# Cross-attention and a ternary FFN on one core: the opening stages interleaved

## What was changed

The first load is now that of the three bias rows, then ctx, then Wk, Wq, Wv, Wo. TensorE no longer waits for all constants before its first turn, but for the f32 identity. The turns of Wq, Wv and Wo stand between the eight key projections, with the first normalisation beside them. The values are projected in five pieces: the tails (26 rows of each batch, now with the four batches interleaved) behind the turns of x, batch 0 behind the projection of q, batch 1 in the middle of the row maxima, batches 2 and 3 behind them. w1 and w2 are loaded, summed and rounded by quarters. ScalarE multiplies, adds the rounding constant and subtracts it again; VectorE only clips. w1 is rounded in slot -1 and turned in slot 0; w2 is summed and rounded in slot 0 and turned in slot 1, its copies to fp8 and the column sum on ScalarE. The f16 forms of both go to hqb instead of h; WvT goes to the place of w2T, and the high and low keys to hqb.

```diff
-            for i, W in enumerate((Wk, Wv, Wq, Wo)):
-                sp.dma_start(wnat[:, i], W.rearrange("(i p) k -> p i k", p=P)).then_inc(w_ld[i], 16)
-                if i == 0:
-                    sp.dma_start(ctxm, ctx_in[:, 0:P, :].rearrange("b p d -> p b d")).then_inc(ctx_ld, 16)
-                    sp.dma_start(ctxt, ctx_in[:, P:S, :].rearrange("b p d -> p b d")).then_inc(ctx_ld, 16)
             for i, b in enumerate((bo, bk, bv)):
                 sp.dma_start(osb[0:1, i, :], b.rearrange("(a d) -> a d", a=1)).then_inc(brow_in, 16)
+            sp.dma_start(ctxm, ctx_in[:, 0:P, :].rearrange("b p d -> p b d")).then_inc(ctx_ld, 16)
+            sp.dma_start(ctxt, ctx_in[:, P:S, :].rearrange("b p d -> p b d")).then_inc(ctx_ld, 16)
+            for i, W in enumerate((Wk, Wq, Wv, Wo)):
+                sp.dma_start(wnat[:, i], W.rearrange("(i p) k -> p i k", p=P)).then_inc(w_ld[i], 16)
...
+                sp.wait_ge(su_tp, 3 * KT + k * KT)
+                c = slice(k * CG, (k + 1) * CG)
+                sp.dma_start(w1nat[:, c], w1.rearrange("(c p) k -> p c k", p=P)[:, c]).then_inc(w_in[k], 16)
...
+                if s == -1:
+                    for q in k_out:
+                        sp.wait_ge(q, 64)
+                    sp.wait_ge(const_ok, CONSTS)
+                    fetch_kb(0)
+                    fetch_k(0)
+                    load_x(1, 1)
+                    sp.wait_ge(su_kvh, 2 * NG + 1)
+                    store_v(-1)
...
-            pe.wait_ge(const_ok, CONSTS)
+            pe.wait_ge(const_ok, 2)
...
+            for n in range(2 * KT, 3 * KT):
+                turn_weight(n)
+            pe.wait_ge(const_ok, CONSTS)
+            for u in range(2 * NG):
+                for n in turns_ahead(u):
+                    turn_weight(n)
+                if u == 0:
+                    pe.wait_ge(su_hi, 3 * KT)
+                    pe.wait_ge(su_lo, 3 * KT)
+                    pe.wait_ge(biaslo_in, 32)
+                    pe.wait_ge(bias_ok, 2)
+                if u >= 2:
+                    pe.wait_ge(su_kvl, u - 1)
+                k, half = divmod(u, 2)
+                cols = slice(half * PAIR, (half + 1) * PAIR)
+                terms = [(WkT[:, a, i, k * P:(k + 1) * P], ctxT[:, c, i, cols])
+                         for i in range(KT) for a, c in ((0, 0), (0, 1), (1, 0))]
+                terms.append((kvrow[:, 0, k * P:(k + 1) * P], onesh[0:2, 0:PAIR]))
+                split_products(A[2 + u % 2][:, 0:PAIR], terms).then_inc(su_kv, 1)
+            pe.wait_ge(su_hi, TURNS)
+            pe.wait_ge(su_lo, TURNS)
+            pe.wait_ge(su_kvl, 2 * NG)
+
+            V_TERMS = [(i, a, c) for i in range(KT) for a, c in ((0, 0), (0, 1), (1, 0))]
+
+            def v_tails():
+
+                for n, (i, a, c) in enumerate(V_TERMS):
+                    for bb in range(NBATCH):
+                        mm(A[4][bb * HD:bb * HD + S1, :], ctxT[:, c, i, bb * S + P:(bb + 1) * S], WvT[:, a, i, :],
+                           start=n == 0, stop=False, tile_position=(0, bb * HD))
+                for bb in range(NBATCH):
+                    r = mm(A[4][bb * HD:bb * HD + S1, :], onesh[0:2, 0:S1], kvrow[:, 1, :], start=False, stop=True,
+                           tile_position=(0, bb * HD))
+                r.then_inc(su_kv, 1)
+
+            def v_main(b):
+
+                if b >= 1:
+                    pe.wait_ge(su_kvh, 2 * NG + b)
+                terms = [(ctxT[:, c, i, b * S:b * S + P], WvT[:, a, i, :]) for i, a, c in V_TERMS]
+                terms.append((onesh[0:2, 0:P], kvrow[:, 1, :]))
+                split_products(A[4 + (b + 1) % 2], terms).then_inc(su_kv, 1)
...
+            def w1_turn(c):
+
+                pe.wait_ge(w_f16, c + 1)
                 if c == 0:
-                    pe.wait_ge(w_step, 9 * w + 8)
-                if w or c >= 2:
-                    pe.wait_ge(w_out, w * CT + c - 1)
+                    pe.wait_ge(w_scale, 1)
+                if c >= 2:
+                    pe.wait_ge(w_out, c - 1)
                 bank = halves(F[c % 2], 512)
                 for k in range(KT):
-                    src_ = w1tern[:, c, k * P:(k + 1) * P] if w == 0 else w2tern[:, k, c * P:(c + 1) * P]
-                    r = tp(bank[:, k * P:(k + 1) * P], src_, identh[:])
+                    r = tp(bank[:, k * P:(k + 1) * P], w1tern[:, c, k * P:(k + 1) * P], identh[:])
                 r.then_inc(w_tp, 1)
...
+            def w2_turn(c):
+
+                if c == 0:
+                    pe.wait_ge(w_f16, CT + KT)
+                if c < 2:
+                    pe.wait_ge(x2_ok, at(1, TT, c + 1))
                 else:
-                    for c in range(CT):
-                        r = mm(F[0][0:1, :], onesh[:, 0:1], w2T[:, c, :], start=c == 0, stop=c == CT - 1)
+                    pe.wait_ge(w_out, CT + c - 1)
+                bank = halves(A[4 + c % 2], 512)
+                for k in range(KT):
+                    r = tp(bank[:, k * P:(k + 1) * P], w2tern[:, k, c * P:(c + 1) * P], identh[:])
+                r.then_inc(w_tp, 1)
+
+            def w2_colsums():
+
+                pe.wait_ge(w_out, 2 * CT)
+                pe.wait_ge(x2_ok, at(1, TT, TT))
+                for c in range(CT):
+                    r = mm(F[1][0:1, :], onesh[:, 0:1], w2T[:, c, :], start=c == 0, stop=c == CT - 1)
                 r.then_inc(w_cs, 1)
...
+                    if s == 0 and 2 <= c < 10:
+                        w1_turn(2 * (c - 2))
+                        w1_turn(2 * (c - 2) + 1)
+                    if s == 0 and c == 10:
+                        w1_colsums()
...
+                if s == -1:
+                    v_tails()
+                if s == 0:
+                    w_sums(1)
                 for k in range(NG):
                     if do_q:
                         project_q(k)
                     if do_a and k == 1:
                         turn_o()
                 if s == -1:
-                    for k in range(CT):
-                        w_turn(0, k)
-                    w_colsums(0)
+                    w_sums(0)
+                    v_main(0)
...
+                if s == 1:
+                    for c in range(CT // 2):
+                        w2_turn(c)
...
+                if s == 1:
+                    for c in range(CT // 2, CT):
+                        w2_turn(c)
...
-                if s == 0:
-                    pe.wait_ge(x2_ok, TT)
                 for n in range(0 if s == NB - 1 else TT * NG):
                     if do_q:
                         query_scores(n // NG, n % NG)
-                    if s == 0:
-                        w_turn(1, n)
+                    if s == -1 and n == 7:
+                        v_main(1)
+                    if s == 1 and n == 4:
+                        w2_colsums()
...
+                if s == -1:
+                    v_main(2)
+                    v_main(3)
...
+            def w_round(w, i):
+
+                part = stage[:, i * 4 * D:(i + 1) * 4 * D]
+                act.wait_ge(w_scale, 3 * (w + 1))
+                copy(part, part, bias=ROUND, scale=mw[:, w, 2:3]).then_inc(w_add, 1)
+
+            def w1_half(c):
+
+                if c % CG == 0:
+                    act.wait_ge(w_clip, c // CG + 1)
+                if c == 0:
+                    act.wait_ge(biaslo_in, 32)
+                if c == CT // 2:
+                    for q in k_out:
+                        act.wait_ge(q, 64)
+                copy(w1tern[:, c, :], w1nat[:, c, :], bias=-ROUND).then_inc(w_f16, 1)
+
+            def w2_half(i):
+
+                if i == 0:
+                    act.wait_ge(w_tp, CT)
+                act.wait_ge(w_clip, KT + i + 1)
+                copy(w2tern[:, i, :], w2nat[:, i, :], bias=-ROUND).then_inc(w_f16, 1)
+
+            def w2_copy(c):
+
+                act.wait_ge(w_tp, CT + c + 1)
+                copy(w2T[:, c, :], halves(A[4 + c % 2], 512), saturate=False).then_inc(w_out, 1)
...
+                if s == -1:
+                    for u in range(2 * NG):
+                        for n in turns_ahead(u):
+                            weight_high(n)
+                        k_high(u)
+                        if u >= 6:
+                            normalise1(2 * (u - 6))
...
+                    if s == 0 and c < 8:
+                        w1_half(2 * c)
+                        w1_half(2 * c + 1)
...
+                if s == 0:
+                    for i in range(KT):
+                        w_round(1, i)
...
+                if s == -1:
+                    v_copy(0)
+                    w_round(0, 0)
+                    w_round(0, 1)
+                    v_copy(1)
+                    w_round(0, 2)
+                    w_round(0, 3)
+                if s == 0:
+                    for i in range(KT):
+                        w2_half(i)
+                if s == 1:
+                    for c in range(CT // 2):
+                        w2_copy(c)
...
+            def w_abssum(w, i):
+
```

(125 more changed lines are left out.)

204 lines of the change are left out of this document (84 added, 120 removed).

## What the kernel has to compute

```python
# x (4, 2048, 512), ctx (4, 154, 512), 16 heads of 32; FFN width 2048
x = x + attn(layernorm(x), ctx)                 # q = ln(x) Wq' + bq, k = ctx Wk' + bk, v = ctx Wv' + bv
#   scores / sqrt(32), key s masked where s > l (l, the row of x in its batch), softmax, @ v, @ Wo' + bo
h = bit_linear(layernorm(x), w1)
h = silu(depthwise_conv1d(h, conv_w, conv_b))   # 3 taps along l
x = x + bit_linear(h, w2)

def weight_quant(w):                            # per tensor
    scale = 1.0 / clip(mean(abs(w)), 1e-05)
    return clip(round(w * scale), -1, 1) / scale
def act_quant(x):                               # per row
    scale = 127.0 / clip(max(abs(x), axis=-1), 1e-05)
    return clip(round(x * scale), -128, 127) / scale
def bit_linear(x, w): return act_quant(x) @ weight_quant(w).T
```

## Where the time went without the edit

| | before |
|---|---|
| profiled execution, us | 1740.04 |
| its span in the trace, us | 1738.3 |
| TensorE busy | 1558.2 us (90%) |
| VectorE busy | 1433.3 us (82%) |
| ScalarE busy | 1028.6 us (59%) |
| GpSimd busy | 937.3 us (54%) |
| granted TensorE clock, mean | 0.95 |
| first score matmul of slot 0 starts at | 135.84 us |
| first exponential of slot 1 starts at | 250.00 us |
| first exponential of slot 2 starts at | 342.44 us |
| row maxima (DVE negm L1505), mean of one | 789 ns |

### Profiler output for the unedited kernel

How to read it: one execution, slowest core, us unless ns; L and a number is a source line. 1 busy time by engine, 2 the same in 40 slices (tenths; PEclk the granted TensorE clock), 3 DMA queues, 4 the chain that set the end, 5 groups by cost and what they waited for, 6 DMA issues and landing times.

```text
span 1738.3 us, 24605 instructions
## 1 busy us (share of the span) xinstructions
PE 1558.2 (90%) x9198; PEld 909.3 (52%) x9198; DVE 1433.3 (82%) x2217; ACT 1028.6 (59%) x1851; POOL 937.3 (54%) x774
## 2 busy tenths in 40 slices
PE   5978789799999999999999999999999999998875
PEld 3437446364646464555546464646555554646322
DVE  4485579789797979797988989797979798997887
ACT  3203138393948576675839393857667584939362
POOL 3000017475656484766747565757476675757453
PEclk9975879799999999999999999999999999999887
DMA  5551020202121030303130201103130303020000
GB/s 151 161 141 34 0 62 1 61 1 62 33 42 60 1 86 1 86 1 90 19 86 1 61 26 35 52 5 85 19 86 1 86 1 86 1 62 1 27 20 31
DMA packets 77558, 80.99 MB, mean 47 GB/s; under 512 B 29248, under 2 KB 55104, under 8 KB 76927
## 3 DMA queue, kind: packets, MB, share of 16 engines
q1 hardware_dynamic: 77439, 79.43, 16.9%
HBM read 34.55 MB, written 19.42 MB: 31 GB/s over the span
## 4 chain that ended last, share of the span: by engine, by line
DVE 38%; issue 22%; PE 16%; ACT 12%; POOL 10%; DMA 1%; SPq 0%; DVEq 0%; ACTq 0%; POOLq 0%
DVE negm L1505 9%; DVE h L1420 8%; POOL h L573 5%; ACT hqb L1022 5%; DVE gall L1345 5%; ACT pexp L1064 4%; POOL gall L571 4%; PE ps L598 3%; DVE qhl L1466 2%; PE ps L742 2%; PE ps L748 2%; DVE hl L1462 2%; DVE xr L1552 1%; PE ps L918 1%; DVE nw L1304 1%
## 5 line engine op out<-in xcount | busy, mean ns | idle before, releaser
L571 POOL TENSOR_TENSOR gall<-gall,cw 128x512 f32<-128x512 f32 x235 | 251.3, 1069 | 257.8 <-DVE h L1420 257.8
L573 POOL TENSOR_TENSOR h<-h,gall 128x512 f32<-128x512 f32 x235 | 329.9, 1404 | 18.4
L576 POOL TENSOR_TENSOR h<-h,r 128x512 f32<-128x512 f32 x240 | 306.4, 1324 | 43.9 <-DVE qb L1545 28.1
L1420 DVE SCALAR_TENSOR_TENSOR h<-gall,cw,h 128x512 f32<-128x512 f32 x256 | 258.6, 1015 | 63.6 <-ACT h L1083 63.6
L742 PEld LDWEIGHTS ps<-va,pexp 128*128 128x128 f32 x2048 | 268.4, 197 | 30.0 <-issue 10.9
L748 PE MATMUL ps<-xqT,w1T 128*128 128x512 f16 x1024 | 260.7, 383 | 17.9 <-DVE gall L1345 17.2
L1345 DVE SCALAR_TENSOR_TENSOR gall<-ps,bias,srow 128x512 f32<-128x512 f32 x256 | 190.1, 743 | 103.9 <-PE ps L748 79.1
L742 PE MATMUL ps<-va,pexp 128*128 128x33 f32 x2048 | 265.6, 275 | 0.0
L918 PE MATMUL ps<-w2T,hqb 128*128 128x512 fp8e4 x960 | 242.5, 381 | 0.0
L1022 ACT ACTIVATE hqb<-h 128x512 f16<-128x512 f32 x256 | 156.0, 669 | 126.0 <-PE ps L918 120.6
L1083 ACT ACTIVATE h<-gall,cb,cw 128x512 f32<-128x512 f32 x256 | 221.7, 866 | 8.5
(11 more groups left out here) (216 smaller groups left out, 2359.4 us busy)
## 6 DMA issues: line engine op xcount, KB each, us to landing
qs<-qhl SPq DMA_DIRECT2D x192, 128.0 KB, 2.6
xr<-in_x SPq DMA_DIRECT2D x16, 1024.0 KB, 5.6
out<-xr SPq DMA_DIRECT2D x64, 256.0 KB
h<-in_L_ffn_w SPq DMA_DIRECT2D x8, 1024.0 KB, 8.4
kst<-kh_scratch SPq DMA_DIRECT2D x32, 38.5 KB
h<-in_L_xattn_Wk SPq DMA_DIRECT2D x1, 1024.0 KB, 5.7
xr<-in_ctx SPq DMA_DIRECT2D x1, 1024.0 KB
h<-in_L_xattn_Wv SPq DMA_DIRECT2D x1, 1024.0 KB, 10.6
```

Source lines behind the costliest of these rows:

```text
L571: gp.tensor_tensor(right, right, cw[:, c, 2:3].to_broadcast([P, TB]), ALU.mult).then_inc(c2m_ok, 1)
L573: gp.tensor_tensor(hc(c), hc(c), right, ALU.add).then_inc(c2p_ok, 1)
L576: gp.tensor_tensor(hc(c), hc(c), r2[:], ALU.mult).then_inc(u_ok, 1)
L1420: ve.scalar_tensor_tensor(out=hc(c), in0=g[:, c % 4, 1:TB + 1], scalar=cw[:, c, 1:2], in1=hc(c), op0=ALU.mult, op1=ALU.add).then_inc(c1_ok, 1)
```

## A guess before measuring

Later slots keep their chain of maxima, exponentials and convolution, so gains up to slot 1's first scores (about 250 us) pass through to the end. Opening 37, slot 0 3 + 17, slot 1 -7: 50 saved, 1687.5 us, range 1671 to 1704.

## Timing with the edit

The edit saved 3.6% of the run time.

The changed kernel takes 1677.57 us (median of 4, 1675.5 to 1681.55), the kernel before 1739.16 (4 runs beside it, 1737.44 to 1743.97). The ratio is 0.9644, 95% interval 0.9615 to 0.9673: 61.6 us less. The profiled execution took 1679.1 us, its span is 1677.3, so the two spans differ by 61.0.

A forecast was written before the change was run, and what follows sets the result against it.

The forecast's parts named there:

- The start: Opening: TensorE starts at about 8 us, not 16.2 behind GpSimd's last memset, saving 8; the bias-row stall goes, saving 2.
- The values: Opening: V's products, 24 of a 39 us block, move into gaps, saving 8 to 10 us, less if tails still take 11.
- Normalisation: Opening, up to the first scores: normalisation leaves the chain, saving 3 us.
- The low parts of q "behind the rounding of w1": Opening: q's low parts start 28 us after its projection began, behind the rounding of w1; 15 us saved.
- The attention of slot 0: Slot 0's attention: VectorE's rounding leaves, 64 turns and column sums arrive; about -3, or +12 if TensorE keeps its clock; counted +3.
- The maxima of slot 0 and what follows: Slot 0's maxima stage falls from 25 us to 14 without w2 copies; w2's column sums and what follows leave: 17 saved.
- Slot 1: Slot 1 pays for 16 turns, copies on ScalarE and column sums: a cost of 7 us.
- The feared case: Slot 0's extra work meets exponentials, half clock costs slot 1 20 us, V's products delay maxima: about 1744; slower 0.02.

## Afterwards

### Why the prediction was right, and which of its terms were off

The forecast was 1687.5 us with a range of 1671 to 1704; 1677.57 lies inside. The forecast gain was 50 us, the measured one 61.6. The main cause of the outcome: work that one block after another had to wait for left the chain of waits ahead of block 0's scores and between slot 0 and slot 1. The first score of slot 0 came 43.4 us earlier (92.4 for 135.8), the first exponential of slot 1 65.0 earlier, slot 1 gave 3.7 back, and the 1396 us from slot 2 to the end passed the rest through. Three moves of this kind were tried alone: with w2's turns, copies and column sums put back beside the row maxima of slot 0 the stage took 31.0 us for 17.7 (kernel 1691.22), with the small value products in their old order 52 of them took 12.3 us for 3.2 (kernel 1692.01), and the kernel before without 15 of w1's 16 turns and copies took 12.2 less.

- The start, 8 us from not waiting for GpSimd's last memset and 2 from the stall on the bias rows: 7.6, and 2.3 net over the turns and the key products (38.6 us before, 36.3 after). Right by the traces; no run undid them.
- The values, 8 to 10 us: this term was mis-sized. The block of 24.1 us went, and its parts added 1.3, 3.0 and 5.5 us where they now stand: 14.3 saved. The forecast had left open that the tails (the last 26 rows of each batch) would still take 11 us one by one. Interleaved they took 3.2; with their order put back, and nothing else, they took 12.3, and the stage grew by 9.0 us. Putting the four main products (52 large ones) in gaps hid only 4.6 of the 12.1 us that they took as a block, in one trace. So in the opening the order of the small products was worth twice the placement of the large ones. Over the whole kernel the two cost the same when undone, 14.4 and 14.7 us by the medians: with the large products in one block TensorE stood nearly idle while the maxima were carried over, entered slot 0 at the lower clock, and the slower of the runs had the lower mean clock (0.959 for 0.969). The Trainium skill, "TensorE: Matmul & The Clock Gate", Part 3 on packing small matmuls, has small outputs on distinct column groups run side by side, with 2.38 times the speed for three groups. This case agrees: four groups of 26 rows gave 12.3 / 3.2 = 3.8, and only when neighbours in the queue were on different groups.
- Normalisation, 3 us: 1.5 (the wait between the last product of keys and values and the turn of x was 3.5 and is 2.0, since the last ScalarE copy of keys still stands ahead of it).
- The low parts of q "behind the rounding of w1", 15 us: the size was near (14.8 on the stage, 17.8 with the 3.0 us of values now inside it), the mechanism named was wrong, so the size was luck. With the rounding of both weights all but left out, the kernel before gained 3.3 us (not clear of no gain at all), and this stage 2.5 of 30.5. With 15 of w1's 16 turns, their copies and sums left out, and the rounding kept, it gained 12.2, and the stage 11.7. The rounding had stood beside the projection of q, which TensorE was busy with anyway; the turns and copies stood behind both. A further 1.7 us came from the clock: the projection of q took 12.2 us at 0.86 before and 10.5 at 1.00 after.
- The attention of slot 0, 3 us, or 12 if TensorE kept its clock: 7.5, though 64 turns and 64 products of column sums were added. The granted clock was 0.57 over this stage before and 0.80 after. That the clock has such a price was shown apart: with idle products in TensorE's waits ahead of it the kernel before took 14.6 us less, 11.4 of them in this stage at a clock of 0.73. Its mean clock over the whole kernel was then 0.967, close to the changed kernel's 0.970, from 0.950; so, as an estimate, some 15 of the 61 us go with the clock; how they spread over the stages was not measured. How the 7.5 divide between the clock and the rounding that left VectorE (4.0 when left out of the kernel before) was not measured in the changed kernel.
- The maxima of slot 0 and what follows, 17 us: 13.3, and 0.7 ahead of them. The 25 us that the forecast took for the maxima were those of a stretch that began 3 us before the first of them; their own were 21.7. With the turns, copies and sums of w2 put back there the stage was again 31.0 us for 17.7.
- Slot 1, a cost of 7: 3.7. The run with w2's turns back in slot 0 had slot 1 at 92.6 us, that of the kernel before (92.4), so all of the 3.7 is their price in the new place, and moving them saves 9.6 net.

The sum of the stages is 61 us by the two traces. The start, normalisation (3 for 1.5) and the maxima of slot 0 (17 for 14.0) were forecast too high, the other steps too careful, and all together they add up to 11. The feared case, the half clock reaching into slot 1 at a cost of 20 us, did not come: slot 1 had a mean clock of 0.95 (0.89 before).

### What to carry to other kernels

Look at what the next block's first instruction waits for, and at what stands in that engine's queue ahead of it. Work with no reader nearby (w2's turns, copies and sums) cost 13.3 us beside the row maxima on the engine that set their pace, and 3.7 a slot later on another engine. Taking away the longest instructions beside a busy engine (14 us of rounding, in two places) gave 3 us; taking away many short ones behind it (16 turns and copies, 13 us) gave 12. Products with small outputs on different column groups belong side by side in the program, not one group after the other.

### What the runs showed of the hardware

The granted clock has a price across stages. Up to the first exponential of slot 2 its mean was 0.82 in the kernel before (342.4 us) and 0.91 in the changed one (281.1 us). Ahead of slot 0 in the kernel before TensorE was busy 1.7 of 5 us from 130 to 135 us, and the clock then stood near 0.5 through most of 50 us of scores although TensorE was busy for 36.0 of the first 36.2 us:

```profile
130.00:140.00 10.00, 5.74 (x25) 3.06 (x23) 9.92 (x4) 2.34 (x4) 0.00 (x0) 0.50 0.54 155
140.00:150.00 10.00, 10.00 (x54) 8.60 (x53) 3.72 (x8) 2.99 (x5) 0.00 (x0) 0.55 0.01 2
150.00:160.00 10.00, 10.00 (x59) 8.43 (x58) 2.57 (x13) 2.99 (x5) 1.01 (x1) 0.62 0.00 0
```

Eight of the f32 products of probabilities and values took 1.84 us at the lower level (1.2 GHz) and 1.02 at the upper (2.4 GHz):

```profile
144.57 1.84 PE L742 MATMUL ps<-va,pexp 128*128 128x33 f32 x8
149.13 1.02 PE L742 MATMUL ps<-va,pexp 128*128 128x33 f32 x8
```

With 79 idle products in TensorE's waits the clock was 1.00 from 133 to 150 us, and then it fell to 0.5 in the middle of the same work. In the changed kernel it did so too, at about 112 and 126 us, while TensorE's records showed over 90% busy:

```profile
110.00:120.00 10.00, 9.55 (x63) 8.25 (x64) 8.23 (x16) 2.88 (x6) 0.59 (x1) 0.60 0.34 113
120.00:130.00 10.00, 9.54 (x110) 8.49 (x110) 5.32 (x6) 4.93 (x9) 0.00 (x0) 0.67 0.01 2
```

The Trainium skill, "Advanced Engine Details and Errata", Clock Domains, has the array's clock gated to 1.2 GHz when idle, and throttled by a power limiter besides. The fall to 0.5 ahead of these stages agrees with that; the falls within them happened with no idle time of that size in the records, so idleness as the profile shows it isn't all. Which of the two it was, no run here separates. The same stage took 41.8 to 45.9 us in four traces whose instructions up to its end are the same or differ only in the place or order of the value products, so differences of 4 us between single traces of these kernels are read with care. Between runs of one kernel the time went with the clock: seven runs of the kernel before took 1732.12 and 1733.30 us at a mean clock of 0.958 and 0.957, and 1738.84 to 1740.32 at 0.950 to 0.954.
